# Top-k selection of every batch moved ahead of the attention units, done in eight-largest passes, and key tiles taken in pairs

## The chip, the cores and the metric

The kernel runs on one core of one Trainium2 chip. The metric is device time in microseconds (us) of one launch, the median of several runs. One execution is also taken by the hardware profiler; every duration below that belongs to a single instruction comes from that execution.

## The reference

Input x is 4 batches of 1024 tokens of width 128, fp32. Layer 1 is a sparse attention over 16 heads of width 8; layer 2 is a full attention over 8 heads of width 16 behind a layer norm, with an expert-sliced projection. What matters here is the first layer:

```python
top_u = max(1, L // TOP_FACTOR)                      # 1024 // 5 = 204
Q, K, V = proj(Wq, bq), proj(Wk, bk), proj(Wv, bv)   # 64 (batch, head) pairs, 1024 x 8
query_norms = jnp.linalg.norm(Q, axis=2)
_, top_idx = jax.lax.top_k(query_norms, top_u)       # 204 tokens of each (batch, head)
Q_sel = jnp.take_along_axis(Q, top_idx[:, :, None], axis=1)
attn = jax.nn.softmax(jnp.einsum('bud,bld->bul', Q_sel, K) * scale, axis=-1)
out_sel = jnp.einsum('bul,bld->bud', attn, V)
out_full = zeros.at[jnp.arange(BH)[:, None], top_idx].set(out_sel)   # other rows stay zero
x = _layernorm(x + out_full_as_tokens @ Wo.T + bo)   # then the second layer
```

Which 204 rows are taken matters; their order does not, since each result goes back to its own row.

## The kernel before, in words

The work runs as seven segments (`segments()`, `run()`): `first` prepares batch 0; `loop1` is run three times and does the first attention of batches 0 to 2 while it prepares the next batch; `last1` does batch 3 and begins layer 2 (its steps are `BETWEEN_1`); `head2`, `loop2` (twice), `last2` and `end` are layer 2. Each engine has its own program, in order, and semaphores join them.

A segment of layer 1 has eight **units**, each a pair of heads. For one unit:

- GpSimd gathers the selected query rows from DRAM in four indirect DMAs (`gather_rows`, L740: 102 rows of 32 bytes each) into a ring of four buffers, three units ahead. The program for unit u is: gather of unit u + 3, then scatter of unit u - 1.
- VectorE splits the rows into bf16 parts (`slot_rows`, L1083 on, two units ahead), TensorE transposes them (`gather`, L1325), ScalarE copies them (`copy_queries`).
- TensorE makes scores once for the row maxima (`max_scores`, L1368, 8 products of 512 columns); VectorE reduces each (`maximum`, L1112), makes the guard, the negated maximum in two bf16 parts (`guard_parts`), TensorE turns it (`turn_guard`), VectorE copies it (`guard_copy`, L1127) and SyncE sends it by DMA into two further rows of the queries (`guard_rows`, L524). The scores of the unit wait for that DMA.
- For each of eight key tiles: scores (L1386), exponential on ScalarE (L812), and values added two tiles behind (`values_behind`, L1398).
- ScalarE copies the sums (`copy_values`, L824, once at the end of each unit), TensorE turns them (`turn_outputs`, L1411), VectorE divides (`norm_outputs`, L1148, one unit later), GpSimd scatters the rows to DRAM in four indirect DMAs (`scatter_rows`, L757).

Between these, `slot()` places the steps of `PREPARE` at key tiles 1, 3, 5 and 7 of each unit: projection of q and squared norms (`squares`), an eleven-round binary search of the 204th largest norm (`round_start`, `round_finish`; each round goes from VectorE to TensorE and back through one PSUM bank), positions by scans (`positions`), a table of row numbers (`digits`, `indices`, `table`), and k and v. The gather of the next batch's first units waits for its `table`. In `first` the same steps run alone.

In `last1` GpSimd also computes deviations for layer norm (`deviations`) and, at unit 4 behind the scatter of unit 3, splits layer 2's queries into bf16 parts (`split_q2`, four operations). SyncE's queue at unit 5 waits for those parts (`store_q2`) ahead of the guard rows of unit 6, so unit 6 and all of layer 2 stand behind `split_q2`.

Of the kernel before, what the change touches and what calls it, by code (L numbers as in the profile page):

```python
# [10 lines left out]
I32 = mybir.dt.int32  # L11

# [31 lines left out]
HI, LO = 13, 16  # L44
RANKS = HI * LO


# [9 lines left out]
SHIFTS = tuple(range(28, 0, -3)) + (0,)  # L57
ROUNDS = len(SHIFTS)


class Layer:
# [15 lines left out]
    def q0(self, u):  # L77
# [8 lines left out]
BANK_STEPS = {"q", "k", "v", "norm", "round", "position", "index", "table", "at", "y", "xt", "q2", "k2", "v2", "ft", "fo"}  # L86
# [8 lines left out]
PREPARE_FIRST = [({"v": 6}.get(step, slot), step, i) for slot, step, i in PREPARE]  # L95
# [14 lines left out]
VECTOR_STEPS = {"first": 56, "loop1": 96, "last1": 47, "head2": 50, "loop2": 51, "last2": 47, "end": 1}  # L110
# [102 lines left out]
def run(engine, body):  # L213

    first, loop1, last1, head2, loop2, last2, end = segments()
    body(first.at(0, None, 0))
    with engine.Fori(0, B - 1) as i:
        body(loop1.at(i, i, i + 1))
    body(last1.at(0, B - 1, 0))
    body(head2.at(0, 0, 1))  # L220
    with engine.Fori(0, B - 2) as i:
        body(loop2.at(i, i + 1, i + 2, i))
    body(last2.at(0, B - 1, None, B - 2))
    body(end.at(0, None, None, B - 1))


def build(nc, t_in, out):
    ctx = ExitStack()
    with ctx:
# [16 lines left out]
        q1_dram = dram("q1_tokens", (1, P, TT * D), F32)  # L246
        att1_dram = dram("attention1", (B, P, TT * D), F32)
# [12 lines left out]
        same_head = sb("same_head", [P, P], BF16)  # L260
        iota_x = sb("iota_x", [P, TT * H1], BF16)
        row_p = sb("row_p", [P, 2])
        diagonal = sb("diagonal", [8 * HI, 8, LO])
        batch_row = sb("batch_row", [P, 1])
        iota_pi = sb("iota_pi", [P, 2], I32)
        lane = sb("lane", [P, 2], I32)
        digit = sb("digit", [P, ROUNDS], I32)
# [3 lines left out]
        xT = sb("xT", [P, T])  # L271
# [3 lines left out]
        n2 = sb("n2", [P, TT * H1])  # L275
        norms = sb("norms", [P, T])
        cmp = sb("cmp", [P, T])
        cum = sb("cum", [P, T])
        norms16 = sb("norms16", [P, T], BF16)
        reach16 = cmp[:, 0:T // 2].bitcast(BF16)  # L280

        n2rep = cmp[:, :].rearrange("p (t h c) -> p t h c", t=TT, c=8)
        pos_row = sb("pos_row", [P, T], BF16)
        pos_i = sb("pos_i", [P, TT, H1], I32)
        dig_i = sb("dig_i", [P, 2, TT * H1], I32)
        dig = sb("dig", [P, 2, TT * H1], BF16)
        hi1 = sb("hi1", [P, TT * H1, HI], BF16)
        lo1 = sb("lo1", [P, TT * H1, LO], BF16)
        lo_row = sb("lo_row", [P, TT, 2, H1, LO], BF16)
        picked = sb("picked", [8 * HI, 512])  # L290
        rank_row = sb("rank_row", [8 * HI, 2, LO])
        idx_f = sb("idx_rows", [HALF, 2, H1])
        ranks = sb("ranks", [H1, RANKS])
        idx_g = sb("idx_gather", [HALF, 2, H1], I32)
        idx_s = sb("idx_scatter", [HALF, 2, H1], I32)
        found = sb("found", [P, 3], I32)
        count = sb("count", [P, 2])
        count_b = sb("count_b", [P, 1], BF16)
# [19 lines left out]
        iota_i = cum[:, 0:TT * H1].bitcast(I32)  # L318
# [31 lines left out]
        xbank_b, ybank_b = xbank[:, :].bitcast(BF16), ybank[:, :].bitcast(BF16)  # L350
# [8 lines left out]
        n2_rdy, cnt_rdy, pos_rdy = sem("norms_ready"), sem("count_ready"), sem("positions_ready")  # L359
        n16_rdy = sem("upper_bits_ready")  # L360
        c_diag, zero_out, q1_out = sem("diagonal_steps"), sem("zeros_stored"), sem("q1_stored")
        dig_rdy, kc_rdy, kr_rdy = sem("digit_rows_ready"), sem("k_cast_ready"), sem("k_rest_ready")
        idx_rdy, ranks_in, idxs_rdy = sem("indices_ready"), sem("ranks_gathered"), sem("scatter_indices_ready")
        b_next = sem("batch_row_ready")
# [3 lines left out]
        k1_out, qk2_out = sem("k1_parts_stored"), sem("second_parts_stored")  # L368
# [68 lines left out]
        def token_rows(dram):  # L437

            return dram[:, :, :].rearrange("b p (x d) -> (b p x) d", d=HD1)
# [21 lines left out]
        def _(sp):  # L461
# [7 lines left out]
            sp.dma_start(xT[:, :], t_in["xT"][0]).then_inc(xT_in, 16)  # L469
# [4 lines left out]
            row(1, "bv", w1_in)  # L474
            for dst, name in ((woT, "WoT"), (q2w, "q_wT"), (k2w, "k_wT"), (v2w, "v_wT")):
                sp.dma_start(dst[:, :], t_in[name]).then_inc(w_in, 16)
# [12 lines left out]
            for b in range(B):  # L489
                sp.dma_start(att1_dram[b], x1[:, :, :].rearrange("p t d -> p (t d)")).then_inc(zero_out, 16)  # L490

            def one(dram, b):

                return dram[bass.ds(b, 1)]
# [74 lines left out]
            def load_xT(seg):  # L569
                sp.dma_start(xT[:, :], one(t_in["xT"], seg.other).rearrange("b d t -> (b d) t")).then_inc(xT_in, 16)  # L570

            def store_k1(seg):
                held(kp_rdy, seg.other + 1)
                for s in range(SLOTS):
                    sp.dma_start(one(k1_dram, seg.other)[:, :, s].rearrange("b d t -> (b d) t"),
                                 k_part[K_SLOTS[s]][:, :]).then_inc(k1_out, 16)

            def store_q1(seg):
                held(y_read, seg.y("q", 1) + 1)
                if seg.layer is not None:  # L580
                    for i in range(RING):
                        held(rows_in[i], gathered(seg.batch, RING + i))
                sp.dma_start(q1_dram[0], q32[:, :]).then_inc(q1_out, 16)

            def turn_ranks(seg):
                held(idx_rdy, seg.other + 1)
                for g in range(2):
                    sp.dma_start(ranks[8 * g:8 * g + 8, :].rearrange("p (a l) -> p a l", l=LO), rank_row[:, g, :]).then_inc(ranks_in, 16)

            def prepared(seg):  # L590

                held(k1_out, seg.other * 96 + 96)
                held(y_read, seg.y("v", 1) + 1)

            def load_between(seg):
                for i in range(2):
                    held(rows_out[i], scattered(seg.other, 6 + i))
                for dst, src in ((x_tok[:, :, :], tokens(t_in["x"], seg.other)),
                                 (att_in[:, :, :].rearrange("p t d -> p (t d)"),
                                  one(att1_dram, seg.other).rearrange("b p n -> (b p) n"))):  # L600
# [38 lines left out]
            def output_stored(seg):  # L639
# [7 lines left out]
                         ("loop1", 3): (store_k1,), ("loop1", 5, "early"): (store_q1, turn_ranks),  # L647
# [7 lines left out]
            def body(seg):  # L655
                if seg.name == "first":
                    store_q1(seg)
                    store_k1(seg)
# [3 lines left out]
                    turn_ranks(seg)  # L662
# [943 lines left out]
```

## Time and profile before

| | |
|---|---|
| median of 3 runs | 1281.44 us (1281.43 to 1281.65) |
| profiled execution, its own time | 1286.48 us |
| its span, first to last instruction | 1284.7 us |
| TensorE / VectorE / ScalarE / GpSimd busy | 70% / 67% / 42% / 31% |
| mean granted TensorE clock | 0.822 |

"Idle before" an instruction is the time for which its engine had nothing running; behind the arrow stands what released it. Matmuls overlap, so their durations don't add up to time. "Issue" as a releaser means that no event of the profile explains the wait. The granted clock is 1.0 at 2.4 GHz and 0.5 at 1.2 GHz; over a stretch it is a mean.

### The profile page before, as it was taken

How to read it: one execution, taken by the hardware profiler on the slowest of the kernel's cores; microseconds unless marked ns; L12 is line 12 of the kernel's file. 1: busy time of each engine (PE TensorE's matmuls, PEld its weight loads, DVE VectorE, ACT ScalarE, POOL GpSimd, SP SyncE). 2: the span in 40 equal slices, each digit the busy share in tenths (PEclk: the TensorE clock that was granted, in tenths of full speed). 3: DMA queues.
4: the chain of work that ended last, by engine and by line, in shares of the span. 5: the costliest groups of instructions: out<-in, count | busy, mean ns of one | idle time of the engine just before them, and what ended most of it. 6: DMA issues, size and time to landing. Idle time of an engine off the chain costs nothing.

```text
span 1284.7 us, 26192 instructions
## 1 busy us (share of the span) xinstructions
PE 901.8 (70%) x8716; PEld 426.5 (33%) x8716; DVE 865.3 (67%) x2095; ACT 537.0 (42%) x1093; POOL 393.2 (31%) x362
## 2 busy tenths in 40 slices
PE   2313563775646756477775889988989888899894
PEld 1111221432213322143332344434444344444342
DVE  4674578554785547855557776877777676688891
ACT  0100231232312323123362556655656466566674
POOL 3006044274441754417576413200140014100000
PEclk9996666676656866567777989999999899899997
DMA  3111002121021110211212311321122301322110
GB/s 115 49 43 34 16 17 80 33 47 32 16 80 32 37 43 16 80 32 41 69 50 100 86 34 51 133 84 51 51 100 84 113 24 51 133 67 69 35 46 23
DMA packets 56758, 73.75 MB, mean 57 GB/s; under 512 B 15409, under 2 KB 30272, under 8 KB 56640
## 3 DMA queue, kind: packets, MB, share of 16 engines
q1 hardware_dynamic: 48448, 71.25, 16.9%
q0 software_dynamic: 8192, 1.03, 1.7%
q8 instruction: 62, 1.02, 0.3%
q14 instruction: 56, 0.46, 0.1%
HBM read 29.81 MB, written 29.25 MB: 46 GB/s over the span
## 4 chain that ended last, share of the span: by engine, by line
PE 42%; DVE 21%; issue 14%; POOL 7%; DMA 6%; ACT 5%; SPq 4%; DVEq 0%; ACTq 0%; POOLq 0%
PE vbank L1398 11%; PE sbank L1386 10%; PE mbank L1368 9%; DVE mx_halves L1112 6%; PE ybank L1310 4%; POOL q_sel L740 3%; POOL attention L757 3%; DMA queries<-g_row 3%; PE xbank L1411 2%; DMA queries<-q_parts 1%; DVE cmp L1001 1%; DVE stats L1152 1%; PE ybank L1446 1%; DMA q_sel<-q_tokens,idx_gather 1%; PE ybank L1306 1%
## 5 line engine op out<-in xcount | busy, mean ns | idle before, releaser
L1112 DVE TENSOR_REDUCE mx_halves<-mbank 128x1 f32<-128x512 f32 (+1 forms) x768 | 492.3, 685 | 175.0 <-PE mbank L1368 159.8
L812 ACT ACTIVATE probs<-sbank 128x512 f32<-128x512 f32 (+1 forms) x768 | 406.1, 566 | 306.4 <-PE sbank L1386 302.9
L1386 PE MATMUL sbank<-queries,keys 128*128 128x512 bf16 (+1 forms) x768 | 276.8, 410 | 45.6 <-ACT probs L812 25.1
L1398 PE MATMUL vbank<-probs,values 128*32 128x128 f32 (+1 forms) x6144 | 288.9, 295 | 3.8 <-ACT pv_sb L824 3.5
L1368 PE MATMUL mbank<-keys,queries 128*128 128x512 bf16 (+1 forms) x768 | 271.4, 435 | 18.3 <-DVE mx_halves L1112 16.0
L757 POOL DMA_INDIRECT attention<-o_sel,idx_scatter x128 | 141.9, 1109 | 267.7 <-DVE o_sel L1148 208.1
L1398 PEld LDWEIGHTS vbank<-probs,values 128*32 128x32 f32 x6144 | 145.4, 115 | 196.5 <-issue 146.1
L740 POOL DMA_INDIRECT q_sel<-q_tokens,idx_gather x128 | 149.0, 1164 | 136.9 <-issue 132.0
L762 POOL TENSOR_TENSOR var<-mv,eps_t 128x8 f32<-128x8 f32 x12 | 2.4, 202 | 431.9 <-DVE mv L1156 431.8
L1331 PE MATMUL xbank<-ident_b,q_slots 102*96 102x102 bf16 x128 | 16.4, 272 | 154.7 <-DVE q_slots L1095 154.7
L1368 PEld LDWEIGHTS mbank<-keys,queries 128*128 128x128 bf16 (+1 forms) x768 | 81.7, 119 | 116.4 <-DVE mx_halves L1112 41.6
L1386 PEld LDWEIGHTS sbank<-queries,keys 128*128 128x128 bf16 x768 | 69.9, 106 | 131.5 <-issue 64.7
L819 ACT ACTIVATE queries<-xbank 96x408 bf16<-96x408 bf16 x32 | 16.2, 506 | 209.0 <-PE xbank L1331 206.3
L1331 PEld LDWEIGHTS xbank<-ident_b,q_slots 102*96 102x96 bf16 x128 | 11.5, 167 | 162.5 <-DVE q_slots L1095 124.7
L1135 DVE RECIPROCAL den<-xbank 128x4 f32<-128x4 f32 (+1 forms) x96 | 16.9, 176 | 61.9 <-PE xbank L1411 61.5
L1001 DVE TENSOR_SCALAR_CACHE_REDUCE cmp<-norms,found 128x1024 f32<-128x1024 f32 (+1 forms) x44 | 56.3, 1279 | 1.6
L1127 DVE COPY g_row<-xbank 8x128 bf16<-8x128 bf16 (+1 forms) x96 | 19.3, 201 | 50.8 <-PE xbank L1376 50.1
L1436 PE MATMUL ybank<-count_b,same_head 128*128 128x1 bf16 x44 | 8.0, 182 | 51.5 <-DVE count_b L1003 44.1
L1411 PE MATMUL xbank<-ident,pv_sb 128*128 128x128 f32 (+1 forms) x96 | 34.5, 359 | 5.5 <-ACT pv_sb L824 3.4
L1306 PE MATMUL ybank<-biases,ones_rows 3*128 3x512 bf16 x40 | 19.3, 482 | 25.4 <-DVE biases L979 18.5
L824 ACT ACTIVATE pv_sb<-vbank 128x128 f32<-128x128 f32 (+1 forms) x96 | 25.9, 269 | 21.8 <-PE vbank L1398 21.7
L1121 DVE TENSOR_SCALAR g_part<-mx 128x4 bf16<-128x4 f32 (+1 forms) x96 | 24.7, 258 | 8.3 <-issue 4.0
(163 smaller groups left out, 795.6 us busy)
## 6 DMA issues: line engine op xcount, KB each, us to landing
k_parts<-k_part SPq DMA_DIRECT2D x48, 256.0 KB
keys<-k_parts SPq DMA_DIRECT2D x64, 192.0 KB, 2.6
values<-v_all SPq DMA_DIRECT2D x32, 256.0 KB, 2.8
q_parts<-q_part SPq DMA_DIRECT2D x24, 256.0 KB
queries<-q_parts SPq DMA_DIRECT2D x32, 192.0 KB, 2.9
values<-v_all SPq DMA_DIRECT2D x32, 128.0 KB, 2.5
xT<-in_xT SPq DMA_DIRECT2D x4, 512.0 KB, 3.8
attention<-x SPq DMA_DIRECT2D x4, 512.0 KB, 3.8
```

The costliest lines, as they stand in the source:

```text
L740: pool.indirect_dma_start(q_sel[:, v % RING, i, :], None, token_rows(q1_dram), at).then_inc(rows_in[v % RING], 16)
L757: pool.indirect_dma_start(token_rows(att1_dram), at, o_sel[:, u % 2, i, :], None).then_inc(rows_out[u % 2], 16)
L812: act.activation(probs[:, kt % RING, 0:L.nq], sbank[kt % 2][:, 0:L.nq], ACT.Exp, scale=L.scale).then_inc(exp_done, 1)
L1001: own(seg, dve.tensor_scalar(reach[:, :], frm[:, :], found[:, 1:2].bitcast(F32), None, ALU.is_ge, ALU.add, accum_out=count[:, 0:1]))
L1112: dve.tensor_reduce(to, mbank[(2 * q + c) % M_BANKS][0:L.qw, :], AX_X, ALU.max).then_inc(max_red, 1)
L1306: pe.matmul(ybank[:, :], ones_rows[:, :], bias, start=True, stop=False)
L1310: return pe.matmul(tile(ybank, t % 4), lhsT, rhs, start=False, stop=(t % 4 == 3))
L1331: ins = pe.transpose(xbank_b[0:ROWS, i * HALF:i * HALF + HALF], q_slots[:, v % 2, frm:frm + ROWS], ident_b[0:HALF, 0:HALF])
L1368: pe.matmul(mbank[(2 * q + c) % M_BANKS][0:L.qw, :], queries[:, s, c0:c0 + L.qw], keys[:, s, c * 512:c * 512 + 512], start=True, stop=True ...
L1386: pe.matmul(sbank[kt % 2][:, 0:L.nq], keys[:, s, kt * P:kt * P + P], queries[:, s, q0:q0 + L.nq], start=True, stop=True).then_inc(score_mm, 1)
L1398: ins = pe.matmul(vbank[VW * g:VW * g + VW, 0:w], values[:, s, c:c + VW], probs[:, kt % RING, g * w:g * w + w], start=(kt == 0), stop=(kt ...
L1411: pe.transpose(xbank[0:w, 0:P], pv_sb[:, u % 2, 0:w], ident[:, :]).then_inc(x_mm, 1)
```

## The change

- **Selection.** The projection of q for all four batches, its squares and the selection leave the units and run in `first`. Norms of 64 (batch, head) pairs are laid on 128 partitions, each holding 512 of the 1024 tokens. VectorE makes 26 passes of `max` (the eight largest of a row), `max_index` (their places) and `match_replace` (put -1 in their stead). Each half row gives a sorted list of 204; the top 204 of a pair come from comparing one half's list with the other's reversed (`merge`). The row numbers hold the batch, so the same table serves gather and scatter; `scatter_indices` and its two GpSimd operations per batch go.
- **k.** All four batches' k is projected, split (GpSimd `k_rest`, ScalarE casts) and stored in `first`. Only the two `v` steps stay in `loop1`, in unit 4.
- **TensorE.** Key tiles of layer 1 are taken in pairs: two scores, then the maximum scores, then the values of both, then gather, turns and steps.
- **VectorE.** In a unit, `maximum(u + 2, 0)` now precedes `norm_outputs(u - 1)`, and `guard_copy(u + 1)` comes after `maximum(u + 2, 1)`.
- **GpSimd's** program for `loop1` is written out three times instead of looped, and no longer waits at the end of a batch for its scatters to land.
- q and the attention in DRAM are stored token by token. The memsets of the guard rows of `keys` and of `q_slots` move behind the first bias split.

The core of the diff:

```diff
-PREPARE = ([(1, "q", 0), (1, "q", 1), (2, "squares", 0), (2, "norm", 0), (3, "norm", 1), (3, "upper", 0)]
-           + [(5, "k", 0), (6, "k", 1), (7, "k_cast", 0), (8, "k_rest", 0), (9, "k_cast", 1), (10, "k_rest", 1)]
-           + [(4 + r, "round", r) for r in range(ROUNDS)]
-           + [(15, "positions", 0), (15, "positions", 1), (16, "positions", 2), (16, "positions", 3)]
-           + [(17, "v", 0), (18, "v", 1), (17, "position", 0), (18, "digits", 0), (19, "index", 0), (21, "table", 0)])
+PREPARE = [(17, "v", 0), (18, "v", 1)]
+PREPARE_FIRST = [(0, "v", 0), (0, "v", 1)]
...
+            def k_rest(b):                                             # GpSimd
+                x, part, r = k_from[b % 2], k_parts[b % 2], k_left[b % 2]
+                pool.wait_ge(kc_rdy, b + 1)
...
+                pool.tensor_tensor(r[:, :], x[:, :], part[0][:, :], ALU.subtract).then_inc(kr_rdy, 1)
...
+                pool.tensor_tensor(part[2][:, :], r[:, :], part[1][:, :], ALU.subtract).then_inc(kp_rdy, 1)
...
+                    for b in range(B):
+                        k_rest(b)
+                    for u in range(3):
                         gather_rows(seg, u)
...
-                        turn_first = seg.prepare and u == 5
...
                         if seg.layer_of(u + 3) is L1:
                             gather_rows(seg, u + 3)
                         if u == 0:
-                            scatter_indices(seg)
+                            outputs_free(seg)
...
-                    for i in range(2):
-                        pool.wait_ge(rows_out[i], scattered(seg.batch, 6 + i))
...
+            def squares(seg, n):                                       # VectorE
+                b, half = n // 2, n % 2
+                q, sq = q_all[:, b, 512 * half:512 * half + 512], cum[:, 512 * half:512 * half + 512]
+                dve.wait_ge(a_read, ROW_Q + n + 1)
+                own(seg, dve.tensor_tensor(sq, q, q, ALU.mult))
+                dve.tensor_reduce(n2[:, :, half, b, :], sq.rearrange("p (t h d) -> p t h d", t=4, d=HD1), AX_X, ALU.add)\
+                   .then_inc(n2_rdy, 1)
+            def take_best(seg):
+                dve.wait_ge(a_read, ROW_ORDER + 1)
+                for i in range(PASSES):
+                    eight = best[:, 0, 8 * i:8 * i + 8]
+                    now, then = left[i % 2], left[1 - i % 2]
+                    own(seg, dve.max(eight, now[:, :]))
+                    done_after(seg, dve.max_index(best_at[:, 8 * i:8 * i + 8], eight, now[:, :]))
+                    if i + 1 < PASSES:
+                        own(seg, dve.match_replace(then[:, :], eight, now[:, :], -1.0))
...
+            def first_steps(seg):                                      # TensorE
+                for n in range(2 * B):
+                    first_q(n)
+                for n in range(2):
+                    first_k(n)
+                turn_norms()
+                for n in range(2, 4):
+                    first_k(n)
+                for n in sorted(seg.steps):
+                    slot(seg, n)
+                for n in range(4, 2 * B):
+                    first_k(n)
+                turn_ranks(0, best, best_rdy, 1)
+                turn_ranks(1, best_row, rowno_rdy, 2)
...
             def first_layer(seg):                                      # TensorE
                 n = L1.units
                 for u in range(n):
-                    for kt in range(TT):
-                        scores(seg, u, kt)
-                        values_behind(seg, u, kt)
-                        if kt == 0 and seg.layer_of(u + 1) is L1:
+                    for k0 in range(0, TT, 2):
+                        pair = (k0, k0 + 1)
+                        for kt in pair:
+                            scores(seg, u, kt)
+                        if k0 == 0 and seg.layer_of(u + 1) is L1:
                             max_scores(seg, u + 1, QTS - 1)
-                        if kt == 2 and ("gather", u + AHEAD) in seg.index:
+                        if k0:
+                            max_scores(seg, u + AHEAD, k0 // 2 - 1)
...
+                        for kt in pair:
+                            values_behind(seg, u, kt)
+                        if k0 == 0 and ("gather", u + AHEAD) in seg.index:
                             gather(seg, u + AHEAD)
-                        if kt == 3 and u:
+                        if k0 == 2 and u:
                             turn_outputs(seg, u - 1)
...
+                        if k0 == 4:
                             turn_guard(seg, u + 1)
```

## Rows read from the trace of the kernel before

**Rows 1.** Page: busy time by engine, and TensorE's granted clock in 40 slices.
```profile
PE 901.8 (70%) x8716; PEld 426.5 (33%) x8716; DVE 865.3 (67%) x2095; ACT 537.0 (42%) x1093; POOL 393.2 (31%) x362
...
PEclk9996666676656866567777989999999899899997
```

**Rows 2.** Windows: stretch, length; busy us (instructions) per engine; clock, DMA share, GB/s.
```profile
286.40:447.60 161.20, 98.03 (x773) 44.25 (x773) 102.40 (x238) 44.13 (x93) 72.62 (x65) 0.68 0.15 41
607.90:705.60 97.70, 67.97 (x589) 31.81 (x589) 61.66 (x150) 39.68 (x89) 65.53 (x60) 0.80 0.26 75
577.20:617.40 40.20, 30.86 (x281) 12.40 (x282) 22.51 (x59) 14.76 (x32) 30.64 (x28) 0.75 0.26 64
438.50:447.60 9.10, 7.05 (x93) 3.07 (x91) 6.64 (x18) 4.13 (x10) 7.27 (x7) 1.00 0.23 54
```

**Rows 3.** Timeline, ScalarE: start, us, instruction, idle before; the copies that end units.
```profile
439.53 0.25 ACT L824 ACTIVATE pv_sb<-vbank 128x102 f32<-128x102 f32 x1
447.62 0.26 ACT L824 ACTIVATE pv_sb<-vbank 128x102 f32<-128x102 f32 x1 [0.89 <-PE vbank L1398]
607.92 0.26 ACT L824 ACTIVATE pv_sb<-vbank 128x102 f32<-128x102 f32 x1 [0.89 <-PE vbank L1398]
```

**Rows 4.** Timeline, GpSimd: first gather, first scatter, one cadence, and `last1`'s work.
```profile
99.57 1.34 POOL L740 DMA_INDIRECT q_sel<-q_tokens,idx_gather  x1 [88.20 <-issue]
...
165.04 1.10 POOL L757 DMA_INDIRECT attention<-o_sel,idx_scatter  x1 [35.69 <-DVE o_sel L1148]
...
439.59 1.13 POOL L740 DMA_INDIRECT q_sel<-q_tokens,idx_gather  x1 [0.30 <-issue]
...
445.25 1.11 POOL L757 DMA_INDIRECT attention<-o_sel,idx_scatter  x1 [0.30 <-issue]
...
450.82 1.08 POOL L757 DMA_INDIRECT attention<-o_sel,idx_scatter  x1 [0.30 <-issue]
...
637.81 0.20 POOL L762 TENSOR_TENSOR var<-mv,eps_t 128x8 f32<-128x8 f32 x1 [6.87 <-DVE mv L1156]
...
640.92 1.20 POOL L757 DMA_INDIRECT attention<-o_sel,idx_scatter  x1 [0.70 <-issue]
...
683.71 2.35 POOL L711 TENSOR_TENSOR q_part<-q,ones_t 128x1024 bf16<-128x1024 f32 x1
...
690.77 2.12 POOL L717 TENSOR_TENSOR q_part<-rest,q_part 128x1024 bf16<-128x1024 f32 x1
```

**Rows 5.** Timeline of the start, VectorE and TensorE.
```profile
11.56 3.47 DVE L961 MEMSET keys<- 2x4096 bf16 x1 [0.91 <-DVE queries L959]
...
17.75 0.47 DVE L979 SCALAR_TENSOR_TENSOR biases<-att,ident,biases 3x256 bf16<-3x256 f32 x1
...
98.26 0.18 DVE L1080 CAST idx_gather<-idx_rows 102x32 int32<-102x32 f32 x1
...
18.99 2.08 PE L1310 MATMUL ybank<-wqT,xT 128*128 128x128 f32 x8
...
133.26 0.57 PE L1331 MATMUL xbank<-ident_b,q_slots 102*96 102x102 bf16 x4 [8.15 <-DVE q_slots L1095]
```

**Rows 6.** Groups of VectorE instructions, by shape: count, busy us, mean ns, idle before.
```profile
L988 DVE TENSOR_REDUCE n<-cum 128x128 f32<-128x1024 f32 x4 | 4.9, 1220 | 0.1
L1025 DVE TENSOR_TENSOR_SCAN cum<-ones_t,norms 128x1024 f32<-128x1024 f32 x4 | 9.2, 2292 | 0.1
L1112 DVE TENSOR_REDUCE mx_halves<-mbank 102x1 f32<-102x512 f32 x256 | 163.8, 685 | 71.4 <-PE mbank L1368 59.8 <-issue 10.6
L1013 DVE TENSOR_TENSOR found<-found 128x1 int32<-128x1 int32 x44 | 7.0, 160 | 1.5
L1001 DVE DVE_READ_ACCUMULATOR cmp<-norms,found 128x1 f32 x44 | 3.7, 83 | 0.0
```

**Rows 7.** Timeline, VectorE while GpSimd runs `split_q2`.
```profile
683.97 0.16 DVE L1120 TENSOR_REDUCE mx<-mx_halves 102x4 f32<-102x8 f32 x1
684.16 1.93 DVE L1121 TENSOR_SCALAR g_part<-mx 102x4 bf16<-102x4 f32 x1
```

More of the change, by code:

```diff
@@ L106 @@
 FINISH = [(7, "ft", 0), (8, "ft", 1), (9, "fo", 0), (10, "fo", 1), (12, "norm4", 0), (14, "norm5", 0)]
-VECTOR_STEPS = {"first": 56, "loop1": 96, "last1": 47, "head2": 50, "loop2": 51, "last2": 47, "end": 1}
+VECTOR_STEPS = {"first": 96, "loop1": 48, "last1": 47, "head2": 50, "loop2": 51, "last2": 47, "end": 1}
 class Segment:
@@ L210, in segments, with run @@
     return out
-def run(engine, body):
+def run(engine, body, unrolled=False):
     first, loop1, last1, head2, loop2, last2, end = segments()
     body(first.at(0, None, 0))
-    with engine.Fori(0, B - 1) as i:
-        body(loop1.at(i, i, i + 1))
+    if unrolled:
+        for i in range(B - 1):
+            body(loop1.at(i, i, i + 1))
+    else:
+        with engine.Fori(0, B - 1) as i:
+            body(loop1.at(i, i, i + 1))
     body(last1.at(0, B - 1, 0))
@@ L349, in build @@
         ybank = ps("ybank", [P, 512])
[L350 removed]
+        xbank_b = xbank[:, :].bitcast(BF16)
+        abank = mbank + sbank
+        k_from, k_left, k_parts = (k32, q32), (rest, norms), (k_part, q_part)
         w1_in = sem("first_weights_loaded")
@@ L1072, in table @@
-            def table(seg):
-                dve.wait_ge(y_mm, seg.y("table", 0) + 1)
-                if seg.layer is not None:
-                    dve.wait_ge(idxs_rdy, seg.batch + 1)
-                    for i in range(RING):
-                        dve.wait_ge(rows_in[i], gathered(seg.batch, RING + i))
-                own(seg, dve.tensor_copy(idx_f[:, :, :].rearrange("p c h -> p (c h)"), ybank[0:HALF, 0:2 * H1]))
-                dve.tensor_copy(idx_g[:, :, :], idx_f[:, :, :]).then_inc(y_read, 1)
-                dve.wait_ge(y_read, seg.y("table", 0) + 1)
+            dve.wait_ge(c_pad, 2)
@@ new lines, in merge @@
+            def merge(seg):
+                n = B * H1
+                dve.wait_ge(a_read, ROW_RANKS + 1)
+                own(seg, dve.tensor_tensor(is_first[:, :, :], ranked[:, 0, :, 0:n], ranked[:, 1, :, n:2 * n], ALU.is_ge))
+                dve.wait_ge(a_read, ROW_RANKS + 2)
+                low, high = ranked_row[:, 0, :, 0:n], ranked_row[:, 1, :, n:2 * n]
+                own(seg, dve.tensor_tensor(row_f[:, :, :], low, high, ALU.subtract))
+                own(seg, dve.tensor_tensor(row_f[:, :, :], row_f[:, :, :], is_first[:, :, :], ALU.mult))
+                dve.tensor_tensor(idx[:, :, :], high, row_f[:, :, :], ALU.add).then_inc(idx_rdy, 1)
@@ L1226, in first_units @@
             def first_units(seg):
-                for n in sorted(seg.steps):
-                    slot(seg, n)
+                for n in range(2 * B):
+                    squares(seg, n)
+                take_best(seg)
+                rank_rows(seg)
+                merge(seg)
                 for u in range(AHEAD):
@@ L1417, in step @@
                 four = range(4 * i, 4 * i + 4)
-                if name == "q":
-                    if i == 0:
-                        pe.wait_ge(xT_in, seg.other * 16 + 16)
-                    row_first(row(0))
-                    for t in four:
-                        ins = on_row(t, tile(xT, t), wqT[:, :])
-                elif name == "k":
-                    ins = pe.matmul(ybank[:, :], wkT[:, :], tile(xT, i, 512), start=True, stop=True)
-                elif name == "v":
+                if name == "v":
+                    if i == 0 and seg.layer is not None:
+                        pe.wait_ge(xT_in, seg.other * 16)
                     row_first(row(1))
```

474 lines of the change are left out of this document (191 added, 283 removed).

## The prediction

> **What bounds the kernel now.** I read the page first, then the busy time by stretch, then the end of every unit, then each engine's timeline where a unit is long. On the page [rows 1] no engine is full: TensorE 70%, VectorE 67%, GpSimd 31%, and TensorE's granted clock is near 0.65 in the first half and 0.9 in the second. So the two halves differ, and shares over the whole span say little. The stretches [rows 2] show it: one turn of `loop1` (286.4 to 447.6 us) takes 161.2 us, in which no engine is busy for more than 102.4; it is paced by a chain of short steps, not by an engine. `last1`, with no selection in it, takes 97.7 us for the same eight units. The last unit of a turn, which has no preparation step, takes 447.62 - 439.53 = 8.1 us [rows 3]; eight of those would be 65. The selection's rounds, each from VectorE over TensorE and back behind the unit's own work, stretch the other units, and the next batch's gathers wait for their end.
>
> Now look at GpSimd when it has nothing to wait for [rows 4]: four gathers from 439.59 to 445.25, 5.66 us, then four scatters to 450.82, 5.57. A unit therefore costs GpSimd 11.2 us, although the page counts only about 1.1 us per transfer as busy; the 0.30 us of idle ahead of each one belongs to it. From 577.2 to 617.4 [rows 2] it ran 28 transfers in 40.2 us, 1.44 each, without a longer pause. So of the engines GpSimd has the most work per unit: VectorE's busy time in a light unit is 6.64 us, TensorE's 7.05 at full clock [rows 2]. It is hidden today since units take 20 us on average.
>
> **The change part by part.** I count along GpSimd's program from the first scatter to the end of `split_q2`, since unit 6 of `last1` and all of layer 2 stand behind that. Before, the table of row numbers is ready at 98.44 [rows 5], the first scatter is issued at 165.04, and `split_q2` ends at 692.89 [rows 4]. What follows it, 1284.7 - 692.9 = 591.8 us, I leave as it is: layer 2's program is the same.
>
> *Selection in `first`.* It replaces 98.44 us of preparation. The two memsets that move behind the bias split give back 3.9 us (3.47 for the one in [rows 5]), fewer constants some 2, so TensorE starts at about 12 instead of 18.5. Eight half batches of q follow instead of two: 2.08 us for the products in [rows 5] and 0.6 for the bias, 2.7 each, 21 us at that speed, or about 14 if they run at full clock. VectorE's squares take two operations on 512 columns each, 8 x 1.45 = 11.6 us, alongside. The transposes of the norms and the copy add about 4 us, so the passes begin between 31 and 41; I take 37. The 26 passes have 77 operations on 128 x 512 fp32. No row shows these operations. The nearest is the reduction of 1024 columns at 1.22 us, half of which is 0.61, the low bound; the 512-column reduction from PSUM, 0.685, with a gap of 0.04 makes 0.73, which I take; the scan, 2.29 for 1024, gives a high bound of 1.15 [rows 6]. That is 47, 56 and 89 us. One line of code can be two instructions, as the accumulator read at 0.083 [rows 6] is; for index and replacement I add 2 x 0.083 per pass, 4 us. Passes end at 37 + 56 + 4 = 97; turning the lists, two copies, and the merge (about ten instructions in a row, of 0.2 to 1.1 us) add 5. The table is ready at 102, for all four batches: **+3.6 us** against 98.4, bounds 88 and 135.
>
> By the Trainium skill (Vector Engine (DVE) Microarchitecture Reference, § 3.9 The match/index hardware and the swap-based sort pattern) a separate instruction that loads the eight values goes ahead of each index search and each replacement. At the 0.16 us and a gap of the smallest rows in [rows 6] that would be 51 x 0.2 = 10 us instead of my 4, and 1085 in the end; no row of this trace shows one.
>
> GpSimd's eight operations of `k_rest` run beside the passes. While `split_q2` ran, a 4-column VectorE operation took 1.93 us instead of about 0.17, but a reduction started inside the same GpSimd operation took its usual 0.16 [rows 7]. A pass reads one tensor as a reduction does, so I take 0; were all eight in the way, 8 x 2.13 = 17 us (2.12 for the like operation in [rows 4]). The Trainium skill (SBUF — State Buffer, at "Reading the diagram") says that whichever starts first holds the shared ports for its whole length, but only against VectorE operations in a two-port mode or with two SBUF inputs. By it a replacement that took such a mode would wait too; the two rows agree with it so far.
>
> Stores of q and k go out under the passes (SyncE issues nothing else there); cost nothing, and up to 10 us if the last k parts came after the table.
>
> *From the table to the first scatter.* Before: 66.6 us. TensorE comes to the third unit's gather at 133.26 [rows 5], 34.8 us after the table, held by VectorE's second bias split, which stays. Behind it unit 0 then carried the next batch's q. Without it I count 8.1 us for the unit [rows 3], 4 for the guard's DMA and 3 to the turned outputs: 34.8 + 15 = 50. **-16.6 us**, bounds -21 and -8.
>
> *The units.* GpSimd has issued 5 blocks of gathers before the first scatter. Up to the end of `split_q2` remain 27 blocks of gathers, 27 x 5.66 = 152.8; 28 of scatters, 28 x 5.57 = 156.0; two `deviations`, 637.81 to 640.92, 3.1 each; `split_q2` itself, 9.2: **324 us** [rows 4]. To that come waits: about 3 for the first `deviations`, which waited 6.9 for its statistics before [rows 4]; 2 per turn for the `v` steps in unit 4; and 6 over all units for TensorE at a low clock (next paragraph). 324 + 15 = 339, against 527.9 before: **-189 us**. Bounds of the waits: 5 and 30.
>
> *Does the rest keep up with 11.2 us per unit?* VectorE: yes (6.64). TensorE: at full clock 7.05 and some 2 of waiting for the guard; at the GpSimd pace the clock was 0.75 [rows 2], and products took up to 1.6 times as long, so a unit needs about 10 to 11. It is close. The pairs take waits for ScalarE off TensorE, `guard_copy` one place later adds up to 1.3 us to the guard's way; both lie inside the slack, and I count them at nothing. If GpSimd did not set the pace they would count. The scatter of unit u - 1 needs `norm_outputs(u - 1)`, which now waits behind `maximum(u + 2, 0)`, and that for the rows of unit u + 2: from the end of that gather to the outputs I count 2.5 + 1.0 + 4 + 1.7 = 9.2 us, less than the 11.2 that GpSimd needs for the two blocks in between. Gathers of one batch no longer wait for a table in the batch before. GpSimd's end-of-batch wait falls away (2 to 3 us each), within the sum already.
>
> **The sum.** +3.6 - 16.6 - 188.9 = -202 us. Against the profiled execution: span 1284.7 to 1083, its time 1286.5 to 1084.5. The median of the runs lies 5.0 below that execution's time, 1281.4; from it the forecast is **1079 us**.
>
> **The rivals.**
> - *TensorE, not GpSimd, sets the units.* TensorE stops at each unit's gather and guard, its clock stays at 1.2 GHz, and a unit takes 13.5 us. For it: 0.68 and 0.75 in [rows 2], with waits in every unit. Against it: if TensorE falls behind GpSimd it no longer waits for gathers, stays busy, and the clock rises, as in the light unit at 1.00 [rows 2]. Price: 28 x 2.3 - 9 = 55, hence 1134.
> - *The passes cost the scan's price*, 1.15 per operation: 89 instead of 60, and 9 for loads and gaps: 1117. For it: replacement writes what it reads; against it: the scan alone in [rows 6] needs two cycles per element, since each result feeds the next.
> - *Units of 9 us.* GpSimd's cadence falls when its index columns are fixed addresses: -28 x 2.2 = -62, 1017. Against it: in `first`, without a loop, the same 1.4 us per transfer hold.
> - *Slower than before.* The eight-value operations read their 512 elements once per value: 8 x 0.53 + 0.16 = 4.4 us each, 77 of them 340 us, all of it ahead of the first unit, since nothing can start without the table: 1079 + 340 - 60 = 1359. It decides from (60 + 202) / 77 = 3.4 us per operation. Against it: no row here reads its input more than about twice (2.29 for 1024 columns, [rows 6]).
> - *The pairing brings nothing* is part of the forecast: it is priced at nothing.
>
> **How the numbers follow.** Forecast 0.75, TensorE's pace 0.10, scan's price 0.06, 9 us 0.03, slower 0.03, others 0.03. Low end: table at 88 (-14), waits 5 (-10), first scatter 5 earlier: 1050. High end: ports 17, passes and loads 10, waits 30 (+15): 1121; that takes in the scan's price and leaves out most of the first rival. A difference under 0.2%, 2.6 us, could not be told from no change. Faster by more 0.96, within 0.01, slower 0.03.
>
> **What would show it.** GpSimd's timeline after: from the first scatter to `split_q2` no pause but 0.30 us, apart from 15 us in all; ends of units 11 to 12 us apart; a turn of 90 to 95 us. The table at 88 to 135. If pauses of GpSimd behind `o_sel` make up more than 30 us, the first rival holds. VectorE's passes at 2.2 to 2.5 us each, and none that is longer while `k_rest` runs. Layer 2 should take 592 us from the end of `split_q2`, within 5; if not, what I left alone has moved.

## The result and the profile after

The changed kernel takes **1137.04 us** (median, 1136.42 to 1139.58) against 1281.43 us before in the same comparison: a ratio of 0.8879, interval 0.8863 to 0.8894. The forecast was 1079, its range 1050 to 1121. The sign was right, and 58 us of the gain are missing. The profiled execution took 1136.89 us, its span is 1134.9.

The page of the changed kernel, busy time by engine, the clock in 40 slices, and two groups (count, busy us, mean ns, idle before and its main releaser):

```profile
PE 831.1 (73%) x8548; PEld 408.3 (36%) x8548; DVE 753.3 (66%) x1863; ACT 521.5 (46%) x1084; POOL 398.4 (35%) x354
...
PEclk9855777777777777777798999899899999899997
...
L1055 DVE TENSOR_REDUCE mx_halves<-mbank 128x1 f32<-128x512 f32 (+1 forms) x768 | 492.5, 684 | 279.7 <-PE mbank L1293 276.5
...
L731 POOL DMA_INDIRECT attention<-o_sel,indices x128 | 139.4, 1089 | 130.6 <-DVE o_sel L1091 99.0
```

Beside [rows 1]: the clock, mostly 0.6 or 0.7 in the first half before, is now 0.7 in each of the sixteen slices of the first attention. VectorE lost 112 us of work, and yet still sits idle ahead of the maxima, for TensorE. GpSimd still waits 99.0 us for `o_sel`, most of it in the first attention (its waits from 148 to 540 us: in all, times, longest):

```profile
POOL attention L731 <- DVE o_sel L1091: 76.8, 22, 22.1
```

The longest, 22.1, stands ahead of the first scatter; 54.7 us remain behind it. The forecast wanted at most some 15 us of pauses there.

One turn of `loop1` in the changed kernel (stretch, length; busy us per engine PE, PEld, DVE, ACT, POOL; clock, DMA share, GB/s) and the copies that end its units (ScalarE's timeline):

```profile
230.50:339.30 108.80, 72.31 (x706) 35.24 (x706) 57.56 (x144) 35.49 (x84) 70.49 (x65) 0.75 0.17 41
```
```profile
246.16 0.26 ACT L794 ACTIVATE pv_sb<-vbank 128x102 f32<-128x102 f32 x1 [0.21 <-PE vbank L1323]
259.78 0.26 ACT L794 ACTIVATE pv_sb<-vbank 128x102 f32<-128x102 f32 x1 [0.21 <-PE vbank L1323]
273.01 0.26 ACT L794 ACTIVATE pv_sb<-vbank 128x102 f32<-128x102 f32 x1 [0.21 <-PE vbank L1323]
286.09 0.26 ACT L794 ACTIVATE pv_sb<-vbank 128x102 f32<-128x102 f32 x1 [0.23 <-PE vbank L1323]
```

A turn takes 108.8 us against the 161.2 of [rows 2], but not the 90 to 95 that the forecast asked for; most units take 13.1 to 13.6 us, not 11 to 12 (the turn's first takes 15.6, the fifth, with the `v` steps, 15.1, the last 11.4). And again no engine is busy for more than 72.3 of the 108.8: a chain of short steps sets the pace once more. Here is its round, from one copy of the guard to the next (chain of the changed kernel that ended last: start, duration, what):

```profile
255.32 0.16 DVE g_row L1070
...
255.50 0.65 SPq L509
...
256.19 2.04 DMA queries<-g_row
...
258.28 0.52 PE sbank L1311 x2
258.80 0.23 PE mbank L1293
...
259.66 0.69 DVE mx_halves L1055
...
260.37 0.17 DVE mx L1063
...
260.57 0.46 DVE g_part L1064
...
261.23 0.23 DVE q_slots L1044
...
261.98 0.28 DVE q_slots L1047
...
262.30 0.58 PE xbank L1256 x4
...
263.65 0.51 ACT queries L789
...
264.28 1.09 PE mbank L1293 x2
...
266.60 0.68 PE sbank L1311 x2
...
268.35 0.68 DVE mx_halves L1055
269.03 0.13 DVE g_row L1070
```

Read it as a ring. The copied guard goes out by DMA and lands at 258.23, 2.9 us later. Only then can TensorE make the unit's first scores, and behind them, in its order, `max_scores(u + 1, 3)`. VectorE reduces these, makes the guard's parts (0.8 us), and only then, in its order, splits the rows of unit u + 2 (1.04 us). TensorE waits for these at the gather; ScalarE copies the queries; TensorE makes `max_scores(u + 2, 0)`, at 1.09 us instead of the 0.59 that two products of the same shape took at 258.63. More tiles and one more maximum on, the next guard is copied: 269.03 - 255.32 = 13.7 us. No step in it waits for GpSimd.

The clock explains the 1.09 (TensorE's timeline, changed kernel):

```profile
258.28 0.52 PE L1311 MATMUL sbank<-queries,keys 128*128 128x408 bf16 x2 [1.71 <-DMA queries<-g_row]
258.63 0.59 PE L1293 MATMUL mbank<-keys,queries 128*102 128x512 bf16 x2
...
262.30 0.58 PE L1256 MATMUL xbank<-ident_b,q_slots 102*96 102x102 bf16 x4 [2.58 <-DVE q_slots L1047]
...
264.28 1.09 PE L1293 MATMUL mbank<-keys,queries 128*102 128x512 bf16 x2 [0.73 <-ACT queries L789]
```

TensorE waited 1.7 us for the guard, 2.6 at the gather and 0.7 for the queries; then its granted clock is 0.50, that is 1.2 GHz, and behind that work it is back at 1.00 (windows of the changed kernel, columns as above):

```profile
264.30:268.00 3.70, 3.70 (x23) 1.53 (x23) 1.92 (x5) 1.17 (x3) 1.62 (x2) 0.50 0.05 2
268.70:273.00 4.30, 2.99 (x49) 1.40 (x40) 2.46 (x6) 1.82 (x4) 3.33 (x4) 1.00 0.06 3
```

TensorE's waits in the changed kernel from 150 to 440 us (in all, times, longest):

```profile
PE xbank L1256 <- DVE q_slots L1047: 53.7, 22, 3.1
PE sbank L1311 <- DMA queries<-g_row: 20.4, 18, 1.8
PE mbank L1293 <- ACT queries L789: 16.5, 21, 0.9
```

Two other readings are needed below: the start, where three passes stand for all (VectorE and GpSimd, changed kernel), and the end of `split_q2`.

```profile
3.42 5.25 DVE L955 CAST ident_b<-ident 128x128 bf16<-128x128 f32 x1 [1.32 <-POOL ident L666]
...
36.17 0.69 DVE L1006 MAX8 best<-left 128x8 f32<-128x512 f32 x1 [1.97 <-ACT left L856]
36.90 0.09 DVE L1007 MATCH_VALUE_LOAD best_at<-best,left 128x8 f32 x1
36.98 0.68 DVE L1007 FIND_INDEX8 best_at<-best,left 128x8 uint32<-128x512 f32 x1
37.59 0.07 DVE L1009 MATCH_VALUE_LOAD left<-best,left 128x8 f32 x1
37.64 0.68 DVE L1009 MATCH_REPLACE8 left<-best,left 128x512 f32<-128x512 f32 x1
...
42.71 0.69 DVE L1006 MAX8 best<-left 128x8 f32<-128x512 f32 x1
...
95.75 0.29 DVE L1033 TENSOR_TENSOR indices<-ranked_row,row_f 102x128 int32<-102x128 f32 x1
```
```profile
41.26 2.13 POOL L701 TENSOR_TENSOR norms<-q,q_part 128x1024 f32<-128x1024 f32 x1
...
147.71 1.10 POOL L731 DMA_INDIRECT attention<-o_sel,indices  x1 [22.09 <-DVE o_sel L1091]
...
531.96 2.45 POOL L684 TENSOR_TENSOR q_part<-rest,q_part 128x1024 bf16<-128x1024 f32 x1
```

By the forecast's own milestones: the table at 96.0 us (forecast 102), the first scatter 51.7 later (50), the end of `split_q2` 386.7 after that (339), the rest 600.5 (592). That is -6.0 + 1.7 + 47.7 + 8.7 = 52 us of span; the other 5 to 6 are the 5.0 taken off for the median, since this execution was an ordinary one. So the loss lies in the units of the first attention.

### The profile page after: what moved, and what is told of

It reads as the page before. It is cut to its first block, busy times and chain, and to the rows that moved or that the text cites. A ratio compares the mean times of both kernels' runs of the same rounds, so it can differ in the third digit from the quotient of the medians.

```text
span 1134.9 us, 25048 instructions
## 1 busy us (share of the span) xinstructions
PE 831.1 (73%) x8548; PEld 408.3 (36%) x8548; DVE 753.3 (66%) x1863; ACT 521.5 (46%) x1084; POOL 398.4 (35%) x354
## 4 chain that ended last, share of the span: by engine, by line
PE 50%; DVE 21%; issue 8%; DMA 7%; ACT 6%; SPq 4%; POOL 3%; ACTq 0%; DVEq 0%; POOLq 0%
PE vbank L1323 13%; PE sbank L1311 13%; PE mbank L1293 13%; DVE mx_halves L1055 6%; DMA queries<-g_row 6%; PE ybank L1235 3%; SPq L509 2%; PE xbank L1336 2%; DVE best_at L1007 2%; DVE best L1006 2%; PE ybank L1368 2%; DMA queries<-q_parts 2%; DVE left L1009 1%; ACT probs L782 1%; ACT queries L789 1%
## 5 line engine op out<-in xcount | busy, mean ns | idle before, releaser
L782 ACT ACTIVATE probs<-sbank 128x512 f32<-128x512 f32 (+1 forms) x768 | 397.5, 566 | 364.8 <-PE sbank L1311 363.4
L1311 PE MATMUL sbank<-queries,keys 128*128 128x512 bf16 (+1 forms) x768 | 254.2, 411 | 69.8 <-DMA queries<-g_row 35.5
L1323 PE MATMUL vbank<-probs,values 128*32 128x128 f32 (+1 forms) x6144 | 259.4, 293 | 0.1
L1323 PEld LDWEIGHTS vbank<-probs,values 128*32 128x32 f32 x6144 | 153.4, 118 | 174.7 <-issue 105.9
L731 POOL DMA_INDIRECT attention<-o_sel,indices x128 | 139.4, 1089 | 130.6 <-DVE o_sel L1091 99.0
L716 POOL DMA_INDIRECT q_sel<-q_tokens,indices x128 | 142.8, 1115 | 71.7 <-issue 71.7
L1293 PEld LDWEIGHTS mbank<-keys,queries 128*128 128x128 bf16 (+1 forms) x768 | 90.7, 121 | 156.2 <-issue 57.6
L1336 PEld LDWEIGHTS xbank<-ident,pv_sb 128*128 128x128 f32 (+1 forms) x96 | 14.1, 147 | 27.9 <-issue 23.9
L1301 PE MATMUL xbank<-ident_b,g_part 128*8 128x128 bf16 (+1 forms) x96 | 22.5, 234 | 2.0 <-DVE g_part L1065 2.0
L678 POOL TENSOR_TENSOR q_part<-q,ones_t 128x1024 bf16<-128x1024 f32 x4 | 9.4, 2356 | 35.4 <-ACT q L834 35.3
```

The costliest lines, as they stand in the source:

```text
L716: pool.indirect_dma_start(q_sel[:, v % RING, i, :], None, token_rows(q1_dram), at).then_inc(rows_in[v % RING], 16)
L731: pool.indirect_dma_start(token_rows(att1_dram), at, o_sel[:, u % 2, i, :], None).then_inc(rows_out[u % 2], 16)
L782: act.activation(probs[:, kt % RING, 0:L.nq], sbank[kt % 2][:, 0:L.nq], ACT.Exp, scale=L.scale).then_inc(exp_done, 1)
L1293: pe.matmul(mbank[(2 * q + c) % M_BANKS][0:L.qw, :], queries[:, s, c0:c0 + L.qw], keys[:, s, c * 512:c * 512 + 512], start=True, stop=True ...
L1311: pe.matmul(sbank[kt % 2][:, 0:L.nq], keys[:, s, kt * P:kt * P + P], queries[:, s, q0:q0 + L.nq], start=True, stop=True).then_inc(score_mm, 1)
L1323: ins = pe.matmul(vbank[VW * g:VW * g + VW, 0:w], values[:, s, c:c + VW], probs[:, kt % RING, g * w:g * w + w], start=(kt == 0), stop=(kt ...
```

## The experiments

**Which resource sets 13 us?** Two theories: the ring of TensorE and VectorE just read, or GpSimd after all. A third question was whether the low clock is the cause or a result. Each of the first four runs is the changed kernel with one edit.

*Rows first.* VectorE's order alone:

```diff
+                    if seg.layer_of(u + AHEAD) is L1:
+                        slot_rows(seg, u + AHEAD)
                     if seg.layer_of(u + 1) is L1:
                         maximum(seg, u + 1, QTS - 1)
                     guard_parts(seg, u + 1)
-                    if seg.layer_of(u + AHEAD) is L1:
-                        slot_rows(seg, u + AHEAD)
```

> VectorE splits the rows of unit u + 2 first thing in unit u, ahead of maximum(u + 1, 3) and the guard parts; nothing else differs from the changed kernel. Ring theory (each unit is a ring of guard DMA, maximum, guard parts, row split, gather, query copy, part of it at a low clock, and GpSimd has slack): the 2.6 us for which TensorE waits at the gather go, a unit takes 11.5 to 12 instead of 13.2, time 1085 to 1110. GpSimd theory (its 11.2 us of transfers and the wait between scatter and outputs set the unit): its work and order are the same, so 1137 within 5.

Measured: 1083.67 us (1079.95 to 1088.03), ratio 0.8435, interval 0.84 to 0.8471. One step of VectorE's program, moved up, gives back 53 us, a little more than expected. Its trace shows the forecast's picture: GpSimd's scatters follow each other by 11.27 us, its waits for `o_sel` between the first of them and `split_q2` fall from 54.7 to 5.7 us, and VectorE's largest wait is now the gathered rows themselves (GpSimd's timeline, then VectorE's waits from 150 to 440 us, both of this kernel). TensorE still waits 38.7 us at the gather in that stretch, but now because these rows come late from GpSimd.

```profile
153.33 1.11 POOL L731 DMA_INDIRECT attention<-o_sel,indices  x1 [0.30 <-issue]
...
164.60 1.11 POOL L731 DMA_INDIRECT attention<-o_sel,indices  x1 [0.30 <-issue]
```
```profile
DVE q_slots L1044 <- DMA q_sel<-q_tokens,indices: 52.2, 18, 9.5
DVE mx_halves L1055 <- PE mbank L1293: 44.4, 53, 3.5
```

In the changed kernel the first of these waits does not occur at all in that stretch; there the second is 117.5 us.

*Half of the scatters* (the other half of the attention's rows stays zero; the counts that wait for them are halved too):

```diff
-                for i in range(QTS):
+                for i in (0, 2):
```

> Only two of the four scatters per unit are issued, so half of the attention's rows stay zero; GpSimd's work per unit falls from 11.2 to 8.4 us. Ring theory: GpSimd had slack in nearly every unit, so 1137 within 7 (a few us less at the batch ends). GpSimd theory: units of 11 us or less, 1070 to 1090.

Measured: 1126.65 us (1124.79 to 1129.3), ratio 0.8775, interval 0.8746 to 0.8804. Some 2.8 us less GpSimd work per unit moves the time by 10 us out of some 80 that it would take off GpSimd, a little more than the 7 that the theory of the ring allowed; TensorE's wait at the gather stays at 53.4 us. GpSimd does not set the pace of the changed kernel.

*Both orders as before*: the selection ahead stays, but TensorE takes single key tiles and VectorE has its order of before.

> The selection stays ahead of the units, but TensorE takes single key tiles and VectorE keeps its order, both as in the kernel before. If the new orders make the waits: units at GpSimd's pace of 11.2 to 11.5, 1080 to 1095. If the ring is there in either order: 1130 to 1150. If the new orders shorten the ring as intended: above 1150.

Measured: 1078.37 us (1075.22 to 1080.08), ratio 0.8398, interval 0.8367 to 0.843. This is the forecast. From its first scatter to the end of its `split_q2` lie 478.41 + 2.12 - 142.11 = 338.4 us, against 339 foretold (GpSimd's timeline of this kernel):

```profile
142.11 1.10 POOL L731 DMA_INDIRECT attention<-o_sel,indices  x1 [17.94 <-DVE o_sel L1091]
...
478.41 2.12 POOL L684 TENSOR_TENSOR q_part<-rest,q_part 128x1024 bf16<-128x1024 f32 x1
```

That the whole time fits to 1 us is partly luck: the first scatter came 10 us sooner than the forecast's 102 + 50, the stretch behind `split_q2` took 4.7 us longer than 592, and the 5.0 taken off for the median did not apply. But the selection is worth what the forecast said, and it is the two new orders, which the forecast priced at nothing, that cost 59 us.

*Filling the waits.* In `loop1`, in every unit but the fifth, TensorE makes three products ahead of the first scores and five ahead of the gather; nobody uses them:

```diff
+            def fill(seg, u, n):
...
+                for _ in range(n):
+                    pe.matmul(ybank[:, :], queries[0:ROWS, s, 0:P], keys[0:ROWS, s, 0:512], start=True, stop=True)
...
+                        if k0 == 0:
+                            fill(seg, u, 3)
...
+                            fill(seg, u, 5)
                             gather(seg, u + AHEAD)
```

> In loop1, in every unit but the fifth, TensorE makes three extra products of 512 columns ahead of the unit's first scores and five ahead of the gather, into a bank that nobody reads then; they fill its waits and keep it busy. Clock theory (the ring is long because TensorE idles and so runs at 1.2 GHz for part of each unit): the clock rises from 0.75 to above 0.9, 21 units fall from 13.2 to 11.5, time 1095 to 1110. Ring theory without the clock: 1137 or up to 15 more.

Measured: 1106.08 us (1103.43 to 1112.78), ratio 0.8636, interval 0.8593 to 0.8678. Work that is thrown away makes the kernel 31 us faster (window of one turn, columns as above):

```profile
221.52:324.18 102.66, 77.44 (x762) 37.52 (x762) 56.70 (x144) 35.49 (x84) 71.63 (x66) 0.87 0.19 44
```

The turn's clock is 0.87 instead of 0.75. Between the two profiled executions, 18.0 us of the gain lie between the first scatter and the end of `split_q2` (386.7 to 368.7 us), 2.8 ahead of that, and 12.3 behind it, where no product was added; so the filling is worth 18 of the 47.7 us that were lost in the units, and the rest is not shown to be its doing. The wait at the gather falls to 33.9 us, but five of the added products stand where that wait was, so this alone says little. That units with more work in them are shorter says it: the clock is not only a result of the ring's waits, it lengthens the TensorE steps inside the ring, and with them the ring.

**Which of the two orders is it?** Of the two crossed kernels only one has a time. The pairs with VectorE's order of before can't run: in that order VectorE's step of a unit also stands ahead of `slot_rows`, and in `last1` that step waits for a product that TensorE makes behind its gather, which waits for those rows.

*Single tiles alone*: TensorE's order as before, VectorE's new one kept.

> The changed kernel with TensorE's single key tiles as before, VectorE's new order kept. Pair theory: with single tiles max_scores(u + 1, 3) is issued one tile earlier and the gather one tile later, so two tiles of work lie between and VectorE is through in time: 1078 to 1100 us, units of 11.3 us as GpSimd sets. Order theory: 1120 to 1140 us.

Measured: 1131.12 us (1123.48 to 1132.71), ratio 0.8795, interval 0.8754 to 0.8837. My theory that the pairs alone are at fault fell. The trace suggests why; no run of its own tests it. With single tiles TensorE turns the guard at 268.64 (after waiting 0.53 for `o_sel`, which VectorE now makes behind a maximum) and makes `max_scores(u + 2, 1)` after it; VectorE copies the guard behind that maximum, at 271.04 (TensorE's and VectorE's timelines of this kernel):

```profile
268.64 0.21 PE L1301 MATMUL xbank<-ident_b,g_part 102*8 102x102 bf16 x1 [0.53 <-DVE o_sel L1091]
...
271.04 0.19 DVE L1070 COPY g_row<-xbank 8x102 bf16<-8x102 bf16 x1
```

In this pairing the copy is 2.2 us late. With the pairs that place costs nothing, as the next run shows. So what is slow is how the two orders meet: single tiles take 1078 us with VectorE's order of before, and the pairs take 1084 with one step of VectorE's new order moved.

*The guard's copy sooner*, in the changed kernel:

```diff
-                    maximum(seg, u + AHEAD, 1)
                     guard_copy(seg, u + 1)
+                    maximum(seg, u + AHEAD, 1)
```

> The changed kernel with guard_copy(u + 1) put back ahead of maximum(u + 2, 1) in VectorE's order. In the trace of the changed kernel the copy starts at 268.95, 0.07 us after TensorE turned the guard (268.67 + 0.21), so its later place should cost nothing, as the prediction counted: 1130 to 1140 us. If the later place does lengthen the round of every unit by a part of the maximum's 1.29 us: 1105 to 1125 us.

Measured: 1132.42 us (1127.17 to 1138.83), ratio 0.8834, interval 0.8786 to 0.8882; that of the changed kernel is 0.8863 to 0.8894. No difference that can be told. The later place costs nothing with pairs, since there the guard is turned behind the maximum's scores anyway.

*The last scores first*, in TensorE's order of the changed kernel:

```diff
+                        if k0 == 0 and seg.layer_of(u + 1) is L1:
+                            max_scores(seg, u + 1, QTS - 1)
                         for kt in pair:
                             scores(seg, u, kt)
-                        if k0 == 0 and seg.layer_of(u + 1) is L1:
-                            max_scores(seg, u + 1, QTS - 1)
```

> The changed kernel with max_scores(u + 1, 3) issued ahead of the unit's first scores instead of behind them, VectorE's order unchanged. Theory of the round (guard's DMA, then the unit's first scores, then max_scores(u + 1, 3), then VectorE's maximum, guard parts and rows, then the gather on TensorE): these last scores need no guard, so they are done while TensorE waits for it, and the rows are ready some 1.9 of the 2.6 us sooner that TensorE waits at the gather. Units fall from 13.2 us to GpSimd's 11.3: 1083 to 1100 us. If the round is not through the guard's DMA: 1125 to 1140 us.

Measured: 1095.41 us (1091.77 to 1104.68), ratio 0.8576, interval 0.8531 to 0.8621. The ring can be cut at TensorE's end too: scores that need no guard no longer stand behind the guard's DMA, and VectorE is done with them sooner; TensorE's wait at the gather falls from 53.7 to 37.4 us. Together with rows first, this pins the failure down. What the pairs did is put the gather right behind `max_scores(u + 1, 3)`, with the two values between; with single tiles two further tiles lay there. VectorE's `slot_rows` stayed behind the maximum of those same scores. That one place was not turned to fit.

**What limits next?** Rows first, with half of the scatters:

> Rows first in VectorE's order (as in e1_rows_first), and only two of the four scatters of each unit are issued, so half of the rows of the attention stay zero. In e1_rows_first the scatters follow each other by 11.27 us. If GpSimd sets that pace once the ring is short, a unit goes to TensorE's own time of 9 to 10 us: 27 units give back 35 to 60 us, 1025 to 1050 us. If the ring of TensorE and VectorE still takes 11 us by itself, 1070 to 1084 us. The same edit on the changed kernel itself gave 10 us.

Measured: 1019.08 us (1014.18 to 1027.23), ratio 0.7957, interval 0.7906 to 0.8008. The same cut in GpSimd's work that gave 10 us in the changed kernel gives 65 here, more than the 35 to 60 expected. Most of its units end 8.7 to 8.8 us apart (ScalarE's timeline); a turn takes 74.4 us, at a clock of 0.95:

```profile
221.60 0.26 ACT L794 ACTIVATE pv_sb<-vbank 128x102 f32<-128x102 f32 x1 [0.21 <-PE vbank L1323]
230.32 0.26 ACT L794 ACTIVATE pv_sb<-vbank 128x102 f32<-128x102 f32 x1 [0.21 <-PE vbank L1323]
239.12 0.26 ACT L794 ACTIVATE pv_sb<-vbank 128x102 f32<-128x102 f32 x1 [0.21 <-PE vbank L1323]
```

Both orders as before, with half of the scatters:

> Both orders as before, and only two of the four scatters of each unit, so half of the attention's rows stay zero. It tells what the orders of before take per unit once GpSimd does not set the pace: their first units end 10.2 to 10.4 us apart, which gives 1045 to 1060 us; the pairs with rows first gave 8.8 us and 1019 us. If 1019 or less, the pairs are worth nothing even then.

Measured: 1058.64 us (1056.06 to 1060.52), ratio 0.827, interval 0.8251 to 0.8288. So the pairs are worth having: with half of the scatters, the pairs with rows first beat single tiles with VectorE's order of before by 40 us. The two runs differ in both engines' orders, so the 40 us belong to the two together. With all scatters, GpSimd hides that: 1084 and 1078.

**The start.** Both orders as before, with GpSimd's memsets of the value tiles behind the constants:

```diff
+            pool.wait_ge(c_rdy, 1)
             pool.memset(v1_all[:, :, :, :, :], 0.0).then_inc(c_pool, 1)
             pool.memset(v2_all[:, :, :, :], 0.0).then_inc(c_pool, 1)
...
-            pool.wait_ge(c_rdy, 1)
```

> Both orders as before (as in e3_orders_before), and GpSimd's memsets of the two value tiles are issued behind the constants instead of ahead of them. VectorE's four small constant operations took 5.25 us beside that memset. If the memset held them, they take 0.3 us or less each, VectorE's passes begin 4 to 5 us earlier and all of the rest with them: 1072 to 1075 us, against 1078. If they were long for another reason, or the start is hidden, 1076 to 1080 us.

Measured: 1072.03 us (1067.89 to 1078.58), ratio 0.8372, interval 0.8335 to 0.8409; this is the fastest version here that leaves nothing out. The cast takes 0.23 us instead of 5.25 (VectorE's timeline of this kernel), the passes start at 30.89, and the first scatter at 137.88, each 4.2 to 4.3 us sooner than in the run with both orders as before (35.15 and 142.11):

```profile
3.42 0.23 DVE L955 CAST ident_b<-ident 128x128 bf16<-128x128 f32 x1 [1.32 <-POOL ident L666]
```

The two intervals overlap (0.8367 to 0.843 without the edit), so the times alone don't prove the gain; the trace does up to the first scatter. Another 6 us between these two profiled executions lie behind `split_q2` (596.5 and 590.4 us), where the program is the same; nothing shows that they are the edit's.

## Why the prediction was wrong, point by point

- **Selection: right.** A pass takes 2.18 us (36.17 to 38.35), just under the 2.2 to 2.5 foretold; 26 take 55.9, against 60 counted. Each index search and each replacement has a separate load ahead of it, of 0.09 and 0.07 us: the 51 of them are 4 us, the term in the sum, and not the 10 that the prediction also names. The Trainium skill has these loads (Vector Engine (DVE) Microarchitecture Reference, § 3.9 The match/index hardware and the swap-based sort pattern), and the trace agrees. The pass from 40.53 to 42.71 ran beside GpSimd's operation at 41.26 and was no longer than the rest, nor was any pass while `k_rest` ran (35.81 to 64.11): cost 0, as taken. The rivals of the scan's price and of a read for each value are out.
- **Start: right in sum, wrong in detail.** The constants came 5 us late, since the cast beside GpSimd's memsets took 5.25 us, and TensorE began at 16.43, where 12 was taken. Yet the passes began at 36.17, where 37 was taken: the eight half batches took 15.7 us, where 21 was counted.
- **From the table to the first scatter: right**, 51.7 against 50. With rows first, and with both orders as before, it is 142.1 - 95.0 = 47.
- **GpSimd's work: right**, 324 + 15. Both orders as before took 338.4 us, rows first (483.44 - 142.08) 341.4. Only the parts of the 15 fell otherwise: in the first of these runs 8.3 us went to the wait of the first `deviations`, where 3 was counted, and 6.6 to waits for `o_sel`.
- **"Does the rest keep up with 11.2 us per unit?" This step failed.** It compared engines one at a time: VectorE 6.64 us, TensorE 10 to 11 with its waits. It walked one ring, through GpSimd's rows and outputs (9.2 us), and not the other, through the guard, the last scores, the maximum, the rows and the gather, which is 13.7 us long. "Both lie inside the slack, and I count them at nothing" was half right: with the pairs the guard's copy does cost nothing, but the place of the gather against `slot_rows` took all of the slack. In place of 15 us of waits stood 15 + 47.7.
- **The first rival was the true one**, at 13.5 us a unit and 1134, with a chance of 0.10. Its own sign held: GpSimd's pauses behind `o_sel` came to 54.7 us, over the 30 that were to decide. That 1134 lies so near 1137 is partly luck, since it put 55 us on the units, which grew by 47.7, and nothing on the stretch behind `split_q2`. The argument against it was the error: "if TensorE falls behind GpSimd it no longer waits for gathers". The name misled me. TensorE waits at the gather not for GpSimd's rows but for VectorE's split of them, and these rows lay ready; a wait on an engine in the same ring does not go away when TensorE falls behind. So the clock, 0.75, did not rise either, and it lengthened the ring that lowered it.
- **What I left alone moved by 8.7 us, and the cause stays open.** In the changed kernel VectorE's `split_k2` met GpSimd's `split_q2`: its four operations took 1.84, 3.03, 2.72 and 3.02 us, where they took 0.68, 1.23, 0.70 and 1.23 in the run with both orders as before. That meeting does not explain the 8.7. In the filled kernel the two met as well (0.68, 3.02, 2.73 and 3.02 us), and its stretch behind `split_q2` took 588.2 us; with single tiles alone they did not meet, and it took 602.8. So the same program took 588 to 603 us from one profiled execution to the next, and the granted clock went with it, 0.94 in the shortest and 0.92 in the longest. What sets that clock there was not isolated.

## What to carry to other kernels

When a long chain is taken out of a loop, look for the next ring before you name the next engine: start at one instruction, follow who waits for whom through every engine's written order until you are back at it one unit later, and add it up. Do it for each ring, and with the durations at the clock that those waits bring about. When one engine's order is turned, check for every product it waits for that the maker's order brings it in time; here one step on the other engine was worth 53 us.

## What the runs showed of the hardware

- Throwing work at TensorE's waits made the kernel 31 us faster, 18 of them in the units (clock of a turn 0.75 to 0.87), although its 168 added products are 44.2 us of TensorE's time by the page.
- A VectorE cast of 128 x 128 took 5.25 us beside two GpSimd memsets in a row, the first of which had begun 0.08 us earlier and the second of which ended at 8.60, and 0.23 us when the memsets began after it. The three operations on one column behind it ended no sooner.
- The eight-value operations ran at the price of a reduction of 512 columns (0.69, 0.68, 0.68 us, beside the 0.685 of [rows 6]), whichever of search, index or replacement.
